# Deciding a branch ahead of a stage change, whole query units from split operands, and unread products in TensorE's waits

**Trace summary.** One profiled execution on the slowest core, in us unless ns is written; L12 is line 12 of the kernel. 1 busy time (PEld: TensorE's weight loads), 2 busy tenths in 40 slices (PEclk: granted clock), 3 DMA queues, 4 the chain that ended last, 5 costly groups with the idle time before them and its releaser, 6 DMA issues.

```text
span 1457.2 us, 20715 instructions
## 1 busy us (share of the span) xinstructions
PE 1373.8 (94%) x8014; PEld 631.9 (43%) x8014; DVE 590.9 (41%) x1377; ACT 1086.6 (75%) x1357; POOL 47.5 (3%) x70
## 2 busy tenths in 40 slices
PE   7999989998779999999999999999999999999977
PEld 5667766786432223223322322332334333433437
DVE  5646676677740204313332331342441243144232
ACT  3543434455459999999999999799888788788843
POOL 2010000001010000000000000000000000000000
PEclk9999999999979999999999999999999999999998
DMA  9410001001268100000010353601000000000000
GB/s 306 164 47 1 1 0 58 1 1 53 72 164 119 31 23 13 27 27 14 12 52 14 46 107 62 158 30 37 24 12 16 23 12 12 23 15 1 5 11 15
DMA packets 35044, 66.00 MB, mean 45 GB/s; under 512 B 6202, under 2 KB 20092, under 8 KB 34204
## 3 DMA queue, kind: packets, MB, share of 16 engines
q1 hardware_dynamic: 29580, 43.24, 13.1%
q0 software_dynamic: 5360, 21.37, 4.1%
HBM read 42.70 MB, written 22.02 MB: 44 GB/s over the span
## 4 chain that ended last, share of the span: by engine, by line
PE 79%; ACT 10%; DVE 7%; issue 3%; DMA 0%; DVEq 0%; SPq 0%; ACTq 0%
PE PS L1474 27%; PE PS L1457 20%; ACT PX L1008 7%; PE PS L1556 2%; PE PS L1524 2%; PE PS L1244 2%; PE PS L1247 2%; PE PS L1206 2%; PE PS L1257 2%; PE PS L1207 2%; PE PS L1208 1%; PE PS L1505 1%; PE PS L1071 1%; PE PS L1539 1%; PE PS L1507 1%
## 5 line engine op out<-in xcount | busy, mean ns | idle before, releaser
L1008 ACT ACTIVATE PX<-PS 128x1024 f32<-128x1024 f32 (+1 forms) x928 | 869.9, 1108 | 99.8 <-PE PS L1457 77.5
L1474 PE MATMUL PS<-PX,V 128*32 128x512 f32 (+1 forms) x3712 | 498.8, 609 | 5.5 <-ACT PX L1008 4.0
L1457 PE MATMUL PS<-QST,stack 50*128 50x512 f32 (+1 forms) x1856 | 375.5, 467 | 12.1 <-ACT PX L1008 7.2
L1457 PEld LDWEIGHTS PS<-QST,stack 50*128 50x128 f32 (+1 forms) x1856 | 155.1, 184 | 391.4 <-ACT PX L1008 354.2
L1474 PEld LDWEIGHTS PS<-PX,V 128*32 128x32 f32 (+1 forms) x3712 | 74.0, 108 | 153.5 <-issue 130.9
L2139 DVE COPY OT<-PS 128x512 f32<-128x512 f32 x32 | 22.1, 692 | 214.1 <-PE PS L1474 213.3
L836 ACT ACTIVATE PH<-PS 128x512 fp32r<-128x512 f32 (+1 forms) x52 | 31.2, 600 | 82.8 <-PE PS L1187 73.0
L2174 DVE RECIPROCAL REC<-REC 128x256 f32<-128x256 f32 x30 | 52.6, 1753 | 1.0
L1556 PE MATMUL PS<-W,HIDT 128*128 128x256 f32 x192 | 44.6, 385 | 4.6 <-ACT HIDT L991 4.6
L854 ACT ACTIVATE TR<-PS,small 128x128 f32<-128x128 f32 x32 | 10.0, 364 | 51.2 <-PE PS L1247 51.2
L1866 DVE TENSOR_TENSOR PL<-PEXP,PH 128x512 fp32r<-128x512 f32 (+1 forms) x52 | 35.8, 689 | 28.0 <-ACT PEXP L837 27.2
(11 more groups left out here) (220 smaller groups left out, 1565.7 us busy)
## 6 DMA issues: line engine op xcount, KB each, us to landing
QST<-q_parts SPq DMA_DIRECT2D x192, 64.0 KB
q_parts<-PARTS POOLq DMA_DIRECT2D x16, 512.0 KB, 3.6
stack<-k_parts SPq DMA_DIRECT2D x24, 200.1 KB, 6.8
stack<-k_parts SPq DMA_DIRECT2D x18, 256.0 KB
k_parts<-KPARTS POOLq DMA_DIRECT2D x8, 512.0 KB, 3.2
v_cross<-V POOLq DMA_DIRECT2D x1, 3328.0 KB, 12.1
V<-v_cross SPq DMA_DIRECT2D x2, 1664.0 KB, 13.3
k_parts<-PARTS POOLq DMA_DIRECT2D x6, 512.0 KB, 3.3
```

The costliest lines, as they stand in the source:

```text
L1008: act.activation(exp_place(a, h)[0:kr, :, :], PS[0:kr, slot:slot + 2, :], ACT.Exp, scale=SCALE).then_inc(at["exp"], 1)
L1457: ins = pe.matmul(PS[0:kr, score_slot(a, h) + jj, :], KST[a][lo:lo + NROW, pair, kt * P:kt * P + kr].bitcast(F32R), QST[lo:lo + NROW, pair ...
L1474: ins = pe.matmul(PS[32 * j:32 * j + 32, 6, :], V[0:kr, kt, 2 * (g // 2 * GH + j) + g % 2, :], exp_place(a, 2 * (c * steps + t) + j // 2)[ ...
```

**Timings so far.**

- time, median of 3: 1455.71 us (1455.01 to 1456.9)
- the profiled execution: 1458.83 us, its span 1457.2 us
- TensorE busy: 1373.8 us (94%)
- ScalarE busy: 1086.6 us (75%)
- VectorE busy: 590.9 us (41%)
- exps, line 1008: 928, 869.9 us busy, 99.8 us idle ahead of them
- mean granted TensorE clock: 0.975

**Computes.**

```python
h = _layernorm(x, ln1_g, ln1_b)
x = x + _mha(h, h, sa_wq, sa_bq, sa_wk, sa_bk, sa_wv, sa_bv, sa_wo, sa_bo)
h = _layernorm(x, ln2_g, ln2_b)
x = x + _mha(h, context, ca_wq, ca_bq, ca_wk, ca_bk, ca_wv, ca_bv, ca_wo, ca_bo)
h = _layernorm(x, ln3_g, ln3_b)
h = jax.nn.gelu(h @ mlp_w1.T + mlp_b1, approximate=False) @ mlp_w2.T + mlp_b2
return x + h
```

**Modification.** Flag 1 is decided in the last self chunk (step 59) and loaded into a register at step 61; flag 2 is loaded three steps ahead of the end of the first cross chunk. The last value product of the self stage is issued behind the first scores of the cross stage, and the second half of the cross values is loaded behind the query and key loads of the cross stage. The query units (`u`) are made from weights and operands that are each split into a rounded part and a rest, in six products of the float32r kind where there were two plain float32 products of 512 columns (a plain one shows as two records); each unit is made whole in one step of the self stage, where it was made in two halves three steps apart. The norms (`n`) are made whole too. Products of the identity with a row tensor, which nobody reads, are put at four places of TensorE's program: three ahead of the first flag's product and two behind it, two behind the last sums, four behind the last projections.

```diff
-PARTS_OF = {"y": 1, "h": 1, "u": 2, "n": 2, "m": 2, "o": 4, "flag": 1, "w1": 1}
+PARTS_OF = {"y": 1, "h": 1, "u": 2, "n": 2, "m": 2, "o": 4, "flag": 1, "w1": 1, "wq": 1}
 REST = [
-    {"y": [5, 8, 11, 14], "h": [19, 22], "u": [25, 28, 38, 41], "n": [54, 57]},
+    {"y": [5, 8, 11, 14], "h": [19, 22], "u": [27, 27, 40, 40], "n": [54, 54]},
     {"y": [5, 7, 9, 11], "h": [17, 18], "m": [20, 20, 22, 22, 24, 24, 27, 27, 29, 29, 31, 31, 33, 33, 35, 35],
      "o": [37, 37, 37, 37, 41, 41, 41, 41, 45, 45, 45, 45, 49, 49, 49, 49]},
 ]
-LAST_REST = {"y": [5, 7, 9, 11], "h": [16, 17], "u": [19, 19, 21, 21], "n": [30, 30], "flag": [36], "w1": [42, 45]}
+LAST_REST = {"y": [5, 7, 9, 11], "h": [16, 17], "u": [20, 20, 22, 22], "n": [30, 30], "flag": [36], "w1": [42, 45]}
+FIRST_REST = {"wq": [20]}
 HAT_STEP = (16, 13)
 GELU_STEP = 36
 LOOK = 3
+FLAG_STEP, FLAG_LOAD = 59, 61
 END = CHUNK // 2
...
                     ev[t].append((o, kind, j // n, j % n, j % n == n - 1))
             ev[HAT_STEP[a]].append((o, "hat", 0, 0, True))
+        else:
+            for kind, at in FIRST_REST.items():
+                for t in at:
+                    ev[t].append((0, kind, 0, 0, True))
+        if a == 0 and c == CHUNKS - 1:
+            ev[FLAG_STEP].append((0, "flag", 0, 0, True))
         return ev
...
             else:
-                sp.wait_ge(A[0]["pv"], HALVES // 2)
+                load_values(GROUPS - 1, HALVES // 2)
                 sp.dma_start(W1[:], d["w1T"].rearrange("(c p) n -> p c n", p=P)).then_inc(S["w1_loaded"], 16)
                 sp.dma_start(W2[:], d["w2T"].rearrange("(c p) n -> p c n", p=P)).then_inc(S["w2_loaded"], 16)
...
                 qkv(stage3[DENSE[k]])
         last_tiles()
+
+        def unread(bank, n):
+
+            for _ in range(n):
+                pe.matmul(PS[:, bank, :], ident[:], rows1[:, 0:2, :], start=True, stop=True)
+
+        pe.wait_ge(S["rows1_loaded"], 16 * (len(ROWS1) + 1))
+        pe.wait_ge(S["l0_concat"], TILES)
+        unread(3, 3)
         pe.wait_ge(S["squares"], CQ)
         pe.wait_ge(S["v_unit_taken"], TILES)
...
                 pe.matmul(PS[0:1, 7, 0:HEADS], sm(TB + f, 1, HEADS), ident[0:HEADS, 0:HEADS], start=True,
                           stop=True).then_inc(A[DECIDES[f][0]]["flag_row"], 1)
+                if f == 0:
+                    unread(3, 2)
             def wait_k_stack(i):
...
                 pe.wait_ge(s_kst[a][i], 16 * (KLOADS + ones))
-            def general(f):
+            def load_flag(f):
+
+                pe.wait_ge(A[DECIDES[f][0]]["flag"], decision(f)[2])
+                return pe.value_load(flag[0:1, f:f + 1], min_val=0, max_val=1)
+
+            def general(f, bounded):
                 n_chunks = DECIDES[f][2]
-                pe.wait_ge(at["flag"], decision(f)[2])
-                bounded = pe.value_load(flag[0:1, f:f + 1], min_val=0, max_val=1)
                 def one(c):
...
                     pe.sem_inc(at["decided"], 1)
-            decide(a)
-            general(a)
-
-            def scores(c, n, first):
+            if a == 0:
+                decide(0)
+                general(0, load_flag(0))
+            else:
+                general(1, bounded)
+
+            def scores(c, n, first, a=a, at=at, NK=NK, steps=steps):
                 h = c * steps * 2 + n
...
                 q = c - 1
+                if kind == "o":
+                    pe.wait_ge(at["mlp_taken"], q * TPC + i + 1)
+                    return
                 s_, value = {"sums": (at["sums_taken"], c * GP + i // 2), "y": (at["y_taken"], q * TPC + i + 1),
                              "h": (at["hc"], 2 * q + i + 1), "u": (at["unit_taken"], 2 * q + i + 1),
                              "n": (S["norms_taken"], 3 * CHUNKS + q + 1),
                              "m": (at["unit_taken"], HID // P * q + i + 1),
-                             "o": (at["mlp_taken"], q * TPC + i + 1),
-                             "flag": (A[1]["flag"], decision(2)[2])}[kind]
+                             "flag": (A[1]["flag"], decision(2 if c == CHUNKS else 1)[2])}[kind]
                 pe.wait_ge(s_, value)
...
                     .then_inc(at["sums"], 1)
-            def hidden(out_, i, c, span):
+            def hidden(kind, out_, i, c, span):
                 w = slice(i * P, (i + 1) * P)
-                hi, lo = W1H[c][:, w].bitcast(F32R), W1L[:, c, w].bitcast(F32R)
+                if kind == "u":
+                    hi, lo = CAWQH[:, c, w].bitcast(F32R), CAWQL[:, c, w].bitcast(F32R)
+                else:
+                    hi, lo = W1H[c][:, w].bitcast(F32R), W1L[:, c, w].bitcast(F32R)
                 h_hi, h_lo = HCH[c][:, span].bitcast(F32R), HCL[:, c, span].bitcast(F32R)
                 pe.matmul(out_, hi, h_hi, start=(c == 0), stop=False)
...
                                            XH[:, tt, i * P:(i + 1) * P], ident[:])
                     ins.then_inc(at["hT"], 1)
-                if kind == "u":
-
-                    if first:
-                        pe.wait_ge(at["hc"], 2 * q + 2)
-                    for c in share(2):
-                        ins = pe.matmul(PS[:, 7, :], CAWQ[:, c, i * P:(i + 1) * P], HC[:, c, :],
-                                        start=(c == 0), stop=(c == 1))
-                    if last:
-                        ins.then_inc(at["unit"], 1)
-                if kind == "m":
+                if kind in "um":
+                    if kind == "u" and i == 0 and first:
+                        pe.wait_ge(S["wq_split"], 1)
                     if first:
                         pe.wait_ge(at["hc_lo"], 2 * q + 2)
                     for c in share(2):
-                        ins = hidden(PS[:, 7, :], i, c, slice(0, CHUNK))
+                        ins = hidden(kind, PS[:, 7, :], i, c, slice(0, CHUNK))
                     if last:
                         ins.then_inc(at["unit"], 1)
...
             def chunk(c, first):
-                ev = events(a, first)
+                ev = events(a, first, c)
                 held = None
+                loaded = None
                 scores(c, 0, first)
                 for t in range(steps):
+                    if a == 0 and c == CHUNKS - 1 and t == FLAG_LOAD:
+                        loaded = load_flag(1)
+                    if a == 1 and first and t == GROUPS * NK - 3:
+                        loaded = load_flag(2)
                     if t == 0:
+                        if a == 1 and first:
+                            self_pv(CHUNKS - 1, GROUPS * NKS[0] - 1)
                         if not first:
                             pv(c - 1, steps - 1)
...
                         pv(c, t - 1)
                     for o, kind, i, part, last in ev[t]:
-                        if kind in ("copy", "divide", "hat", "w1"):
+                        if kind in ("copy", "divide", "hat", "w1", "wq"):
                             continue
                         if held is not None and part == 0:
...
                             sums(co, i, A[o])
                         elif kind == "flag":
-                            decide(2)
+                            decide(2 if a == 1 else 1)
                         else:
                             piece(kind, i, co - 1, part, at=A[o])
                     if 2 * t + 3 < 2 * steps:
                         scores(c, 2 * t + 3, first)
-
-            chunk(0, True)
+                return loaded
+
+            bounded = chunk(0, True)
             if a == 1:
-                general(2)
+                general(2, bounded)
                 pe.wait_ge(S["w1_split"], 2)
                 pe.wait_ge(S["w2_loaded"], 16)
             for c in range(1, CHUNKS):
-                chunk(c, False)
+                bounded = chunk(c, False)
+            if a == 0:
+                self_pv = pv
+                continue
             pv(CHUNKS - 1, steps - 1)
-            if a == 0:
-                continue
             sums(CHUNKS, 0)
+            unread(6, 2)
             q = CHUNKS - 1
...
                 for i in range(half * END_TILES, (half + 1) * END_TILES):
                     end_projection(1, i).then_inc(at["y"], 1)
+            unread(6, 4)
             end_turn(0)
             for i in range(units):
...
                 _, c0, n = DECIDES[f]
                 _, column_ready, made = decision(f)
-                ve.wait_ge(S["norms_taken"], (3 + a) * CHUNKS if f != 1 else 4 * CHUNKS - 1)
+                ve.wait_ge(S["norms_taken"], (3 * CHUNKS, 4 * CHUNKS - 1, 4 * CHUNKS)[f])
+                of, at = DECIDES[f][0], A[DECIDES[f][0]]
                 ch(ve.tensor_reduce(sm(QMT, 1, HEADS), sm(QM + c0, n, HEADS), AX, ALU.max))
-                ve.tensor_tensor(sm(TB + f, 1, HEADS), sm(QMT, 1, HEADS), sm(KMT + a, 1, HEADS), ALU.mult) \
+                ve.tensor_tensor(sm(TB + f, 1, HEADS), sm(QMT, 1, HEADS), sm(KMT + of, 1, HEADS), ALU.mult) \
                     .then_inc(at["flag_row"], 1)
                 ve.wait_ge(at["flag_row"], column_ready)
...
```

(46 more changed lines are left out.)

**After the run.** New time over old: 0.9962, so close to no change.

The median is 1450.55 us (1446.77 to 1453.02), against 1456.3 us for the kernel before beside it; the ratio is 0.9962, with a 95% interval of 0.9947 to 0.9976. The profiled execution took 1453.02 us, its span is 1451.4 us, and the mean granted TensorE clock 0.982.

A forecast was written before the change was run, and what follows sets the result against it. ScalarE's exps and PE work between them set the pace from first scores to last exp; outside, PE alternates with VectorE. 4.0 - 0.6 + 0.4 + 1.2 + 1.6 + 0.5 = 7.1 us gained, hence 1448.6 us, range 1444.8 to 1452.2.

The forecast's parts named there:

- Stage change: Between self and cross attention: deciding the flag ahead and moving the last value product behind cross scores gains 4.0 us.
- TensorE's branch at the change: Between self and cross attention: only this branch stays as a cost, with 0.9 us left for it.
- The early load of the flag: In the self stage, ahead of the change to cross attention: loading the flag stalls TensorE once, costing 0.6 us.
- The third flag: At the end of the first cross chunk: loading this flag ahead gives perhaps 0.4 us.
- Products ahead of the attention: At the attention's opening: unread products filling the wait for the first flag return about 1.2 us.
- Query units: Self and cross stages: whole units of split products gain 0.5 us together, with 0.9 saved on the two cross units.
- six split products: In each query unit: they take about a quarter less TensorE time, with 0.93 us idle estimated per unit.
- Products in the end: Behind the last exp: unread products gain 1.6 us, from 1.6 on hidden products and 0.4 on transposes, less possible projection delay.

**Why the prediction's total came out, and its term for the end did not.**

The main cause of the outcome is the stage change between self and cross attention. There ScalarE waited 3.87 us for a flag that was computed only after the last value product, and 1.01 us more behind it at half the TensorE clock. With the flag decided five steps ahead and the last value product behind the first cross scores, the 16 exps around the change take 16.04 us in place of 20.93: 4.89 us, where the median fell by 5.75 us (1456.3 to 1450.55). With this part alone, and everything else as before, the trace shows 16.21 us there; that kernel took 1452.52 us, 0.9976 of the time before (0.9960 to 0.9991).

The prediction said 1448.6 us with a range of 1444.8 to 1452.2. Its terms are compared by the 928 exps of ScalarE, counted from 0, which both traces share. Point by point:

- Stage change, forecast 4.0 us: 4.89. Right in mechanism, a little small. The prediction left 0.9 us for TensorE's branch at the change. The branch costs nothing there: the exps run unbroken over the change, as TensorE's sequencer passes the branch while the array is still at an earlier value product. ScalarE waits only 0.67 us, one exp later, for scores queued behind the last value product. With that product back ahead of the cross scores and the early flag kept, ScalarE waited 1.59 us and the 16 exps took 16.98 us, so the flag's chain is worth 3.95 us and the order 0.94. The trace has the branch at 0.34 us of TensorE's sequencer. The Trainium skill, "Advanced Engine Details and Errata", section Control Flow Timing, gives about 108 ns for a compare-and-branch; here the measured 0.34 us decides.
- The early load of the flag, forecast to cost 0.6 us: nothing. 25 exps in a row, 888.98 to 912.25 us, run without a gap over the flag's product and its load. TensorE's queue was ahead of ScalarE by enough.
- The third flag, forecast to give 0.4 us: nothing. Its wait ahead of one exp (0.09 us) is gone, and the next wait grew from 0.47 to 0.68; exps 612 to 640, which hold both, took 30.50 us before and 30.46 after.
- Products ahead of the attention, forecast 1.2 us: 1.44 between the first and the fifteenth exp, and about 0.27 more ahead of the first, where ScalarE's wait fell from 6.44 to 6.17 us. The granted clock of that stretch is 1.00 where it was 0.53, and ScalarE's gaps of 0.73 and 0.59 us are absent; they, and the 6.44, were back in the kernel that had only the flag part.
- Query units, forecast 0.5 us, as 0.4 lost in the self stage and 0.9 saved in the cross stage: 0.5 saved in the cross stage and about 0.2 in the self stage, so two misses that offset each other. With the plain half units put back, the second and the third self chunk took 0.1 us more each, little against a scatter of 0.1 between kernels, and the cross stretch 0.52 more. In the self stage one whole unit costs about as much as two halves (0.87 against twice 0.43), as forecast. In the cross stage a unit saved 0.22 and 0.32 us of the 1.07 and 1.06 us that it had cost. The prediction had counted the 0.29 us behind it to the unit, and they stayed. It had also taken six split products for a quarter shorter than the plain ones: a unit held TensorE for 1.58 us (954.53 to 956.11) in place of 1.91 (960.05 to 961.96), 17% less.
- Products in the end, forecast to give 1.6 us: they cost 2.3 us. This is the step that failed. From the start of the last exp to the end the kernel took 52.7 us, before 50.4. With these six products (two behind the last sums, four behind the last projections) taken out it took 50.3 us, and its median was 1448.87 us.

Why the end term had the wrong sign. The prediction priced the low clock at what it took from the hidden products (16 in 3.48 us at 0.50) and took for granted that filling part of the waits would remove it; for the delay of the projections it allowed 0.4 us. Two things happened instead. First, the two products behind the sums cannot be passed: they took 3.31 us, most of it at a clock of 0.50, and the projections, whose first operand was ready, waited behind them. With all six, the first hidden product came 20.1 us after the start of the last exp; with none of them, and the clock falling at the same moment (5.0 us after the start of the last exp, against 5.1), it came at 18.7. Second, the four behind the projections left 1.56 and 2.67 us of idle time. The clock then fell behind them, when little idle time was left to hide it in. Before, it fell 12 us after the start of the last exp, and more than half of the 10.2 us at 0.50 (5.6 us) passed while TensorE had nothing to do. With the four it fell again at 18 to 19 us, and the hidden products, which start at 19 to 20 us, ran through more than 5 of those 7 us, where it had been 3.5. The stretch from the first hidden product to the end grew from 31.7 to 32.4 or 32.5 us. The products had moved the low clock from a wait onto work.

With the waits filled to the last (none behind the sums, five products behind the projections, and three more behind the transposes) the granted clock stayed at 1.00 from the projections on, 29 hidden products went through in 3.50 us in place of 16, and that stretch took 30.1 us: about the 1.6 us that the prediction had priced for these products are there once no wait is left. The whole end took 49.5 us, 0.8 less than before. That kernel took 1448.36 us, ratio 0.9930 (0.9917 to 0.9944), below the whole change as it was (0.9947 to 0.9976), though 1.4 us of its trace's lead lies in cross chunks that the two share. Against the kernel with no product in the end, the times show no difference. The Trainium skill, "TensorE: Matmul & The Clock Gate", Part 1, says that the gate has two states, half rate and full rate, set by how busy the array has lately been. The traces agree on the two states: 1.00 and 0.50 are the levels of every settled stretch, and what decides the cost is on which instructions the 0.50 falls.

One part of the end stays open: why the clock falls when it does. In the kernel with the flag part alone, with no unread product there, it fell about 3 us after the start of the last exp and the end took 51.6 us; in that of before it did not fall until 12 us, and took 50.4. So an end varies by about a microsecond from one execution to another. The products' own cost is shown by the two traces whose clocks fell at the same moment (50.3 and 52.7 us), and by two further traces with all six products, whose first hidden product came at 20.1 us as well.

That the total came close is in part luck, as the terms offset one another: the stage change gave 0.9 us more than forecast, the load cost 0.6 less, the products ahead of the attention gave 0.5 more and the units 0.2 more, while the third flag gave 0.4 less and the end 3.9 less. The other 0.8 us of the 5.8 between the two traces came ahead of the first exp, where kernels with the same code differ by more than that.

**What to carry to other kernels.**

A decision that needs only early data, and a last product that nobody needs at once, should leave the seam between two stages; read what the seam costs from the idle time of the engine that sets the pace, on both sides of it. A filler product pays only if it fills the wait up to the next real work and nothing real queues behind it; one that stops short can move a stretch of low clock from idle time onto work. Where both traces issue the same instructions hundreds of times, count them as a ruler: the 5.8 us between the two traces split into terms down to 0.1 us, while single executions of the changed kernel spread over 6 us.

**What the runs showed of the hardware that was not expected.**

- The granted clock fell to 0.50 in the end although TensorE had hardly rested: with the flag part alone, about 3 us after the start of the last exp, 1.1 us into a wait of 1.70 us that was its longest there so far.
- Loading a flag into a TensorE register in the middle of the attention cost ScalarE nothing; at the seam the same chain had 3.87 us of waiting around it.
- The six split products of a query unit (512 columns each) started 0.34 us apart once and then 0.23 us apart, and the next scores came 1.60 us after the first of them (596.71 to 598.31).
- The time from the start of the span to the first exp ranged from 423.4 to 425.7 us among the traces of kernels that share all of the code ahead of it. Another 1.4 us or so lies in where a stretch of low clock falls in the cross stage: from the second exp of the second cross chunk to the last exp, six of the eight traces took 382.0 to 382.3 us and two took 380.6 and 380.7.
